# A recommendation kernel: the beginning reordered, and tile 1's split moved behind tile 0's pair products

**Profiler page.** One profiled execution on the slowest core, in us unless ns is written; L12 is line 12 of the kernel. 1 busy time (PEld: TensorE's weight loads), 2 busy tenths in 40 slices (PEclk: granted clock), 3 DMA queues, 4 the chain that ended last, 5 costly groups with the idle time before them and its releaser, 6 DMA issues.

```text
span 881.3 us, 15690 instructions
## 1 busy us (share of the span) xinstructions
PE 804.4 (91%) x5830; PEld 650.7 (74%) x5830; DVE 597.1 (68%) x947; ACT 525.7 (60%) x1061; POOL 560.3 (64%) x485
## 2 busy tenths in 40 slices
PE   0228899999999999999999999999999999999998
PEld 0214567888787878787878787888878787878885
DVE  2658895877777686868585868686877777683221
ACT  2225665665757574747575757666675757574644
POOL 6777887777878787878787777878787810000000
PEclk9858999999999999999999999999999999999999
DMA  9420112111111111111111121201111101000000
GB/s 212 158 54 10 41 18 49 13 37 27 31 34 29 38 29 38 28 40 24 42 22 46 18 49 16 50 14 37 27 31 33 31 7 48 17 20 17 20 1 0
DMA packets 37418, 32.17 MB, mean 37 GB/s; under 512 B 17131, under 2 KB 33787, under 8 KB 37214
## 3 DMA queue, kind: packets, MB, share of 16 engines
q1 hardware_dynamic: 21950, 27.20, 10.9%
q0 software_dynamic: 15392, 3.97, 5.1%
HBM read 20.61 MB, written 0.01 MB: 23 GB/s over the span
## 4 chain that ended last, share of the span: by engine, by line
PE 71%; DVE 10%; SPq 7%; DMA 6%; ACT 4%; issue 3%; ACTq 0%; DVEq 0%
PE side_b L890 14%; PE acc L837 8%; PE acc L838 8%; PE acc L839 8%; PE ring L818 7%; SPq L349 6%; DMA XB<-X 3%; DVE ZL L624 3%; DMA G<-comb 3%; DVE OH L652 2%; PE side_a L884 2%; PE side_c L853 2%; PE side_b L884 2%; PE side_c L845 2%; PE side_b L886 2%
## 5 line engine op out<-in xcount | busy, mean ns | idle before, releaser
L396 POOL DMA_INDIRECT X<-tbl,idx x481 | 560.1, 1164 | 149.3 <-issue 146.3
L411 ACT ACTIVATE Z<-ring 128x512 f32<-128x512 f32 (+1 forms) x416 | 248.7, 600 | 106.6 <-PE ring L810 59.0
L624 DVE TENSOR_TENSOR ZL<-Z,ZH 128x1024 fp32r<-128x1024 f32 x192 | 233.8, 1218 | 1.8
L616 DVE CAST ZH<-Z 128x1024 fp32r<-128x1024 f32 x192 | 133.8, 697 | 148.2 <-ACT Z L411 145.7
L837 PE MATMUL acc<-ZH,W0H 128*128 128x512 f32 x384 | 221.5, 577 | 10.1 <-DVE ZL L624 9.8
L890 PEld LDWEIGHTS side_b<-G,W 128*128 128x128 f32 x1248 | 153.5, 192 | 7.4 <-ACT G L471 0.2
L818 PE MATMUL ring<-XT,SEL 117*128 117x512 bf16 x384 | 155.6, 407 | 0.0
L890 PE MATMUL side_b<-G,W 128*128 128x128 f32 x1248 | 154.2, 275 | 0.0
L839 PE MATMUL acc<-ZH,W0L 128*128 128x512 f32 x384 | 151.7, 395 | 0.0
L838 PE MATMUL acc<-ZL,W0H 128*128 128x512 f32 x384 | 151.3, 394 | 0.0
L837 PEld LDWEIGHTS acc<-ZH,W0H 128*128 128x128 f32 x384 | 75.6, 197 | 22.8 <-DVE ZL L624 20.6
(11 more groups left out here) (127 smaller groups left out, 1064.5 us busy)
## 6 DMA issues: line engine op xcount, KB each, us to landing
XB<-X SPq DMA_DIRECT2D x512, 20.0 KB
idxb<-sids SPq DMA_DIRECT2D x16, 512.0 KB, 3.9
X<-tbl,idx POOLq DMA_INDIRECT x481, 7.2
W<-w1t SPq DMA_DIRECT2D x1, 2496.0 KB, 13.9
idxb_extra<-xids SPq DMA_DIRECT2D x1, 960.0 KB, 20.0
G<-sel SPq DMA_DIRECT2D x1, 526.5 KB
G<-w0a SPq DMA_DIRECT2D x1, 512.0 KB, 12.3
G<-w0b SPq DMA_DIRECT2D x1, 512.0 KB, 14.6
```

Source lines behind the costliest of these rows:

```text
L396: nc.gpsimd.indirect_dma_start(out=X[:, t % 2, f * D:(f + 1) * D], out_offset=None, in_=tables[f], in_offset=bass.IndirectOffsetOnAxis(ap= ...
L411: A(Z[0:rows, zslots(g).start + k, :], ring[u % BANKS][0:rows, :], ACT.Square).then_inc(z_done, 1)
L616: nc.vector.tensor_copy(ZH[:, slots(g), :], Z[:, zslots(g), :]).then_inc(zh_done, 1)
L624: TT(ZL[:, slots(g), :], Z[:, zslots(g), :], ZH[:, slots(g), :].bitcast(F32), ALU.subtract).then_inc(zl_done, 1)
```

**Timings so far.**

| | us |
|---|---|
| median of 3 runs (lowest to highest) | 884.55 (883.46 to 887.37) |
| the profiled execution, its time | 883.07 |
| the profiled execution, its span | 881.3 |
| TensorE (PE) busy | 804.4, 91% |
| VectorE (DVE) busy | 597.1, 68% |
| ScalarE (ACT) busy | 525.7, 60% |
| GpSimd (POOL) busy | 560.3, 64% |

**Reference program.**

```python
e = jnp.stack([tbl_0[ids[:, 0]], ..., tbl_38[ids[:, 38]]], axis=1)   # (2048, 39, 16)
x0 = h = e
for W in (W0, W1):
    Wr = W[:, :, 0].reshape(128, 39, h.shape[1])
    h = jnp.einsum('bfd,bqd,hfq->bhd', x0, h, Wr)
    outs.append(h)
z = jnp.sum(jnp.concatenate(outs, axis=1), axis=2)                   # (2048, 256)
h = jnp.concatenate([z, dense_ctx], axis=1)
h = jnp.maximum(h @ W_top1 + b_top1, 0.0)
h = jnp.maximum(h @ W_top2 + b_top2, 0.0)
y = h @ W_top3
```

**Patch.** The loads are issued in another order and from two engines' queues: tile 0's ids come first, by themselves; identity and iota are one transfer; the first layer's weights are one transfer from ScalarE's queue, between the two groups of small tables; the ids of tile 1's one-hot go out ahead of the perceptron's weights, and W1 waits for tile 0's split. VectorE clears XB at its start, while the loads run. The split of the perceptron's weights (`prepare_mlp`) moves from within stage 0 to ahead of tile 0's split. Tile 1's split, its turns and its X^T drains move from the last steps of stage 0 to behind tile 0's last `layer1`, with all of TensorE's work for tile 0's products finished first; the second half of the drain goes to VectorE.

```diff
 sync:
-            sp.dma_start(idx[:, :, :], ids.rearrange("p (t f) -> p t f", f=NBIG)).then_inc(idx_ready, 16)
+            sp.dma_start(idx[:, 0:1, :], ids_by_tile[:, 0:1, :]).then_inc(idx_first, 16)
+            sp.dma_start(CONST[:, :], const).then_inc(s_const, 16)
             sp.dma_start(idxb[:, :], sids[0:1, :].partition_broadcast(P)).then_inc(idxb_ready, 16)
+            sp.dma_start(idx[:, 1:NT, :], ids_by_tile[:, 1:NT, :]).then_inc(idx_ready, 16)
             sp.dma_start(SELF, ...
...
+            small_ids(1)
+            sp.dma_start(WT2S[:, :, :], wt2.rearrange("(t p) m -> p t m", p=P)).then_inc(s_w, 16)
...
+            sp.wait_ge(part_l, 1)
+            sp.dma_start(W1[:, :, :], w1t.rearrange("q (f h) -> q f h", h=HID)).then_inc(s_w1, 16)
             sp.wait_ge(s_zero, 4)
-            small_ids(1)
 gpsimd:
-            pool.wait_ge(idx_ready, 16)
+            pool.wait_ge(idx_first, 16)
             for t in range(NT):
+                if t == 1:
+                    pool.wait_ge(idx_ready, 16)
 scalar:
+            nc.scalar.dma_start(TS, ...).then_inc(s_ts, 16)
+            nc.scalar.dma_start(gflat[:, w0at:combat + (FULL + 1) * P], w0).then_inc(s_w0, 16)
+            nc.scalar.dma_start(TSX, ...).then_inc(s_tx, 16)
...
+            prepare_mlp()
             for k in range(len(FIRST_PARTS)):
                 first_part(0, k)
                 second_part(0, k)
...
-                    for k in range(2):
+                    for k in range(2 if n > 0 else 0):
                         if n + 1 < NT and h == split_at(n) + k:
                             first_part(n + 1, k)
...
-                    if n == 0 and h == PREPARE_AT:
-                        prepare_mlp()
...
+                if n == 0:
+                    drain_h(0, CH - 1)
+                    for k in range(2):
+                        first_part(1, k)
+                    for k in range(2):
+                        second_part(1, k)
+                    drain_xt(1, 0)
 vector:
+            nc.vector.memset(XB[:, :, :, :, :].bitcast(F32), 0.0).then_inc(s_zero, 1)
             convert(0)
+            dve.wait_ge(s_const, 16)
             for j in range(KT):
                 build(0, 0, j)
...
-            nc.vector.memset(XB[:, :, :, :, :].bitcast(F32), 0.0).then_inc(s_zero, 1)
             dve.wait_ge(oh_built, 2 * KT)
             convert(1)
             convert_extra(1)
             for j in range(KT):
                 build_extra(1, j)
+            prepare_mlp()
...
+                if n == 0:
+                    low(STEPS - 1)
+                    for k in range(2):
+                        first_rest(1, k)
+                    for k in range(2):
+                        last_part(1, k)
+                    drain_second_xt(1)
 tensor:
-                    if LAG <= g < STEPS * NT + LAG:
+                    if LAG <= g < STEPS * NT + LAG and not STEPS <= g < STEPS + LAG:
                         layer1(g - LAG, h % 2)
                     side(n, h)
+                if n == 0:
+                    for g in range(STEPS - LAG, STEPS):
+                        layer1(g, 0)
+                        layer1(g, 1)
+                    turn_x(1, 0)
+                    turn_x(1, 1, turna)
```

More of the change, by code:

```diff
@@ L73 @@
 H_AT = (5, 8, 12, 15)
-PREPARE_AT = 12
 MLP_FROM = 4
@@ L103, in at_least, with dlrm @@
         engine.wait_ge(semaphore, value)
-def dlrm(nc, ids, sids, xids, tables, tsm, tsx, iota, sel, ident, w0a, w0b, comb, w1t, wt1, b1, wt2, b2, wt3, denset, y):
+def dlrm(nc, ids, sids, xids, tables, tsm, tsx, const, sel, w0, w1t, wt1, b1, wt2, b2, wt3, denset, y):
     ctx = ExitStack()
@@ L115, in dlrm @@
         idx = sb("idx", [P, NT, NBIG], I32)
-        IOTA = sb("IOTA", [P, KT])
+        CONST = sb("CONST", [P, P + KT])
+        IDF, IOTA = CONST[:, 0:P], CONST[:, P:P + KT]
         X = sb("X", [P, 2, NBIG * D])
@@ L150, in dlrm @@
         SELX = sb("SELX", [NSPLIT, FX], BF16)
-        IDF = sb("IDF", [P, P])
         IDB = sb("IDB", [P, P], BF16)
@@ L213, in unit_bank @@
             return (ring + acc[:1])[u % 4][:, :]
-        s_in = sem("constants_loaded")
+        s_const, s_in = sem("constants_loaded"), sem("selections_loaded")
         s_w0 = sem("w0_loaded")
@@ L225, in dlrm @@
         s_top, s_topl = sem("mlp_high_ready"), sem("mlp_weights_ready")
-        idx_ready = sem("idx_ready")
+        idx_first, idx_ready = sem("first_ids_loaded"), sem("ids_loaded")
         idxb_ready = sem("small_ids_loaded")
@@ L248, in dlrm @@
         s_y = sem("y_stored")
-        NCONST, NWEIGHT = 3, 7
+        NWEIGHT = 7
         SPREAD = 16 * NB
@@ L292, in split_at @@
         def split_at(n):
-            return LATE_SPLIT_FROM if n < 2 else SPLIT_FROM
+            return None if n == 0 else LATE_SPLIT_FROM if n == 1 else SPLIT_FROM
         def place(c, m):
@@ L318, in _ @@
         def _(sp):
-            sp.dma_start(idx[:, :, :], ids.rearrange("p (t f) -> p t f", f=NBIG)).then_inc(idx_ready, 16)
+            ids_by_tile = ids.rearrange("p (t f) -> p t f", f=NBIG)
+            sp.dma_start(idx[:, 0:1, :], ids_by_tile[:, 0:1, :]).then_inc(idx_first, 16)
+            sp.dma_start(CONST[:, :], const).then_inc(s_const, 16)
             sp.dma_start(idxb[:, :], sids[0:1, :].partition_broadcast(P)).then_inc(idxb_ready, 16)
+            sp.dma_start(idx[:, 1:NT, :], ids_by_tile[:, 1:NT, :]).then_inc(idx_ready, 16)
             sp.dma_start(SELF, sel.rearrange("p (t m) -> p t m", m=P)).then_inc(s_in, 16)
[L322 to L325, removed]
             sp.dma_start(idxb_extra[:, :, :], xids.rearrange("o (t n) -> o t n", t=LEAD).partition_broadcast(P)
                          ).then_inc(idxbx_ready, 16)
[L328 to L338, removed]
             def small_ids(t):
@@ L363, in store @@
                 sp.dma_start(y[:, c * BC:(c + 1) * BC], YS).then_inc(s_y, 16)
+            small_ids(1)
+            sp.dma_start(WT2S[:, :, :], wt2.rearrange("(t p) m -> p t m", p=P)).then_inc(s_w, 16)
+            sp.wait_ge(s_zero, 1)
+            for r in (HH, LH, HL):
+                sp.dma_start(WTDS[r:r + DENSE, :], wt1[2 * P:2 * P + DENSE, :]).then_inc(s_w, 16)
+            sp.dma_start(WT3[:, :], wt3).then_inc(s_w, 16)
+            sp.dma_start(B1[:, :], b1).then_inc(s_w, 16)
+            sp.dma_start(B2[:, :], b2).then_inc(s_w, 16)
+            sp.wait_ge(part_l, 1)
+            sp.dma_start(W1[:, :, :], w1t.rearrange("q (f h) -> q f h", h=HID)).then_inc(s_w1, 16)
             sp.wait_ge(s_zero, 4)
-            small_ids(1)
             for n in range(NT):
@@ L522, in prepare_mlp @@
                 A(WTD[:, :], WTDS, ACT.Copy).then_inc(s_top, 1)
[L524 to L527, removed]
+            nc.scalar.dma_start(TS, tsm.rearrange("p (j s d) -> p j s d", j=KT, s=NS)).then_inc(s_ts, 16)
+            nc.scalar.dma_start(gflat[:, w0at:combat + (FULL + 1) * P], w0).then_inc(s_w0, 16)
+            nc.scalar.dma_start(TSX, tsx.rearrange("p (j s d) -> p j s d", j=KT, s=NX)).then_inc(s_tx, 16)
+            ts, tsx_flat = TS.rearrange("p j s d -> p (j s) d"), TSX.rearrange("p j s d -> p (j s) d")
+            tp = TP[0:VR, :, :, :, :].rearrange("p j s d x -> p (j s) d x")
+            tpx_flat = TPX[0:VR, :, :, :, :].rearrange("p j s d x -> p (j s) d x")
             act.wait_ge(s_ts, 16)
-            ts = TS.rearrange("p j s d -> p (j s) d")
-            tp = TP[0:VR, :, :, :, :].rearrange("p j s d x -> p (j s) d x")
             A(tp[:, :, :, 0], ts, ACT.Copy).then_inc(ts_high, 1)
@@ L533, in _ @@
             A(tp[:, :, :, 1], ts, ACT.Copy).then_inc(ts_mid, 1)
+            act.wait_ge(s_const, 16)
+            A(IDB[:, :], IDF, ACT.Copy).then_inc(s_cst, 1)
+            act.wait_ge(s_in, 16)
+            A(SELX[:, :], SELF[:, PT, 0:FX], ACT.Copy).then_inc(s_cst, 1)
+            A(SEL[:, :, :], SELF[:, 0:PT, :], ACT.Copy).then_inc(s_cst, 1)
+            act.wait_ge(w0_summed, 1)
+            A(W0P[:, 1:PT, :], W0S[:, 0, 1:PT, :], ACT.Copy, scale=0.5).then_inc(w0_scaled, 1)
             act.wait_ge(s_tx, 16)
-            tsx_flat = TSX.rearrange("p j s d -> p (j s) d")
-            tpx_flat = TPX[0:VR, :, :, :, :].rearrange("p j s d x -> p (j s) d x")
             A(tpx_flat[:, :, :, 0], tsx_flat, ACT.Copy).then_inc(tx_high, 1)
+            copy_small(0, 0)
+            act.wait_ge(w0_mixed, 1)
+            A(W0P[:, 0, :], acc[0][:, 0:HID], ACT.Copy).then_inc(w0_scaled, 1)
             act.wait_ge(tx_rest, 1)
             A(tpx_flat[:, :, :, 1], tsx_flat, ACT.Copy).then_inc(tx_mid, 1)
[L540 to L543, removed]
             act.wait_ge(w0_scaled, 2)
             A(W0H[:, 0:PT, :], W0P[:, :, :], ACT.Copy).then_inc(w0_high, 1)
-            copy_small(0, 0)
             copy_small(0, 1)
             copy_extra(0)
+            prepare_mlp()
             for k in range(len(FIRST_PARTS)):
@@ L576, in _ @@
                             drain_h(n, c)
-                        if 1 <= n <= NT and h == 2 * H_AT[c] + 1 - 2 * STEPS:
```

(62 more changed lines are left out.)

**After the run.** The edit saved 1.1% of the run time.

The changed kernel takes 874.91 us (median of 4 runs, 874.16 to 875.95) against 884.0 us before (median of 4). The ratio is 0.9894, with a 95% interval of 0.9861 to 0.9928: faster by 9 us. The prediction was 876 us. The profiled execution took 875.38 us with a span of 873.6 us.

What follows compares the result with a forecast made beforehand. TensorE was taken to bound stage 1 onward, VectorE's chain the start, with gathers limiting its 11 to 13 us gain; 11 us earlier less 2.5 us in stage 0 nets 8.5 us: 876 us, range 870 to 881.5.

Steps and rivals of the forecast that it cites:

- the mechanism of the beginning: Ahead of stage 0: VectorE's chain sets the first pair sums' start; shortening it brings them from 61.28 to near 50.5 us, 11 us earlier.
- the loss in stage 0: At stage 0's end: tile 1's split, turns and drains lie bare, costing about 2.5 us more than stage 0 saves.
- The clear of XB: VectorE's chain ahead of stage 0: clear 4.33 us, idleness 1.01 and small-ids wait 3.85 come off, 9.2 us together.
- The first layer's weights land 4 to 6 us earlier: Loads ahead of stage 0: the weights no longer stand behind the extra ids in one queue, landing 4 to 6 us earlier.
- The split of the perceptron's weights adds some 2 us: VectorE's chain ahead of stage 0: the perceptron's weights are now split there, adding some 2 us.
- Tile 0's last gather: GpSimd ahead of stage 0: the 26th gather, issued at 38.51 us, hardly moves; its landing leaves the split little before 45 us.
- Stage 0 loses 6 to 7 us of its waits and work: Stage 0: VectorE's work of 31.33 us falls by about 4, and waits go; 6 to 7 us saved.
- tile 1's bare split with drain and refill: Behind the last layer-1 product: 6.6 us of split, turns and drains plus some 2.5 us to drain and refill the pipeline.
- The strongest way to the other side: Gap before stage 1: TensorE's clock falls, stage 1 begins slowly, late landings keep first sum at 60 us; 890 us, slower's chance 0.05.
- What the beginning wins is carried to the end nearly whole: From stage 1 on: TensorE sets the time, busy 49.50 of 54.23 us, so earlier gains or losses reach the end nearly whole.

**Why the prediction was right.**

The change gains 9 us because its new beginning lets TensorE's first pair sum start 13.4 us earlier (47.87 us instead of 61.28), and stage 0, as it is now laid out, gives 5.3 us of that back. The new place of tile 1's split adds nothing that could be measured: with the split put back inside stage 0 and the new beginning kept, the kernel took 874.01 us, against 874.91. The prediction had the mechanism of the beginning and the loss in stage 0, with 11 us gained and 2.5 us given back. Both terms were too small, by 2.4 and 2.8 us, and the two errors cancel: that the total of 876 us came so close was luck.

Point by point (ZF is VectorE's first operation on the squares of a tile's first pairs, and marks where its stage begins):

- *The clear of XB (the buffer of layer 2) and the late request of tile 1's small ids (those for the one-hot products) lie on VectorE's chain, 9.2 us.* Right. With these two alone put back as before, the first pair sum came 8.75 us later and the kernel took 882.1 us, 7.2 us more than after.
- *The first layer's weights land 4 to 6 us earlier.* Right in kind, too small. They landed at about 15.4 us (issued at 1.33, 14.1 us to land) instead of 27.8, 12.4 us earlier. Their sum on VectorE started only 7.4 us earlier, at 20.48 us instead of 27.86, since VectorE now had to wait for tile 0's small ids until 16.03 us; no run tried to bring these forward as well. With the beginning's loads alone back in one queue and in the old order, the first pair sum came 7.65 us later and the kernel took 879.73 us.
- *The split of the perceptron's weights adds some 2 us.* Right: its two VectorE operations took 1.21 and 0.68 us directly ahead of tile 0's split. The clear with the request, and the loads, put back one at a time, add up to 16.4 us, more than the 13.4 us gained; these 1.9 us are part of the difference, and the rest was not taken apart. Neither this split nor the later load of W1 was put back by itself.
- *Tile 0's last gather, issued at 38.51 us and hardly moved, lands little before 45 us and so holds the first pair sum at about 50.5 us.* Mis-sized. The gather was indeed issued late, at 40.47 us, but the split took its fields at 42.90 us, 2.4 us after. ScalarE waited 0.20 us for it, and VectorE, still busy with the fields before, did not wait at all: the gathers came out level with VectorE's chain and did not hold the first sum back beyond 47.87 us.
- *Stage 0 loses 6 to 7 us of its waits and work, and tile 1's bare split with drain and refill costs 9.1 us, so 2.5 us more.* Here the size failed, on both sides. From tile 0's first ZF to tile 1's took 39.96 us before and 45.26 after: 5.3 us more. The bare stretch behind tile 0's products took 10.1 us, and the stage up to it 35.2 us, which is 4.8 us less than before. With the split moved alone, on the kernel before, tile 1's first ZF came 6.5 us later and the kernel took 888.35 us against 883.21.
- *What the prediction did not see* is that the old place of the split would no longer have been free. GpSimd's gathers did not become earlier with the rest: tile 1's last was issued at 77.45 us after and at 73.05 before. With the split put back inside stage 0, and the new beginning kept, ScalarE stood still for 7.93 us until those gathers landed, and the 874.01 us that this kernel took are not told apart from 874.91 us (0.989 and 0.9894 of before, with intervals that cover each other). When six of tile 1's gathers were left out of that kernel, the wait was gone and it took 868.88 us, 14.3 us less than before. So the new beginning wins 12.7 to 13.9 us at tile 0's start wherever the split stands; some 5 us are lost at tile 1 either way, to the bare split or to the gathers. A place inside stage 0 that is late enough for the gathers to have landed was not tried.
- *The strongest way to the other side: the gap behind tile 0's products lets the clock fall, and stage 1 begins slowly.* It did fall. After the gap, in which TensorE had stood still for 3.54 us ahead of the turns, its granted clock was 0.50 (1.2 GHz) from 92 to 100 us and 1.00 (2.4 GHz) again from 104 us; stage 1's mean was 0.92, where before it was 1.00. It cost nothing to be seen: from tile 1's first ZF to tile 2's took 44.8 us after and 45.4 before. Tile 0's last two steps of layer-1 products no longer lie in that stretch (306 matmuls in it, against 319), which may be what paid for it; no run took it apart.
- *What the beginning wins is carried to the end nearly whole.* Right for the change: the lead of 8.1 us at tile 1's start was 8.7 at tile 2's and stayed between 7.7 and 9.7 through all later tiles. It held less well for the parts: putting back the clear and the request moved the end by 7.2 of 8.75 us, putting back the loads by 4.8 of 7.65.

The loads show what two queues do. Tile 0's small ids took 14.33 us from issue to use in the changed kernel, and stood ready at 6.71 us when everything went through one queue; the weights took 24.94 us in one queue and 14.1 from ScalarE's. The Trainium skill says in "DMA: Bandwidth & Descriptors" (Issuing engines are not separate DMA queues) that transfers started by different engines run on the same DMA engines and interleave. The trace agrees: from 1.7 to 16.1 us ScalarE's loads took 52.0% of the 16 DMA engines' time and SyncE's 40.9%. The small ids had less ahead of them in their own queue than in the run with one queue (83.5 KB against 248) and still landed later, so the second queue's loads took the share from them. What the weights owe to the queue and what to their new place in the order, this run does not part, since both were changed at once.

**What to carry to other kernels.**

When a change brings a stage forward, look at every feeder that does not come forward with it: here the first stage came 13.4 us earlier while tile 1's last gather came 4.4 us later, and what had been free overlap turned into a wait of 7.93 us. Two layouts with the same time can hide different limits; moving work out of an overlap cost 5 us where its input was early, and nothing that could be measured where its input was late. In a beginning that waits for its loads, sort the loads by when the chain needs them, and give idle engine time under the loads to clears that somebody will wait for.

**What the runs showed of the hardware.**

A transfer of its own did not make the first tile's ids early. Its 15.5 KB took 5.0 us to land, with ScalarE's loads (500, 1472 and 312.5 KB) issued beside it, where the 248 KB of all ids, first in the only queue, had taken 2.5 us (2.6 us with the changed kernel's loads back in one queue). The first gather started at 6.05 us instead of 3.50.

Gathers landed sooner than the profile of before had let one expect: where its trace could tell, their median was 7.2 us from issue, while those issued from 30 to 50 us of the changed kernel, when the beginning's loads had landed, took 2.3 to 3.1 us, again where the trace could tell. From 0 to 30 us, beside the loads, the median in the changed kernel was 5.3 us.
